# Half of the transposes of x move from TensorE to VectorE

## What was changed

VectorE transposes in 32x32 blocks. From batch 3 on it makes two of the four banks of transposed x, from a second copy of the columns 0 to 255 of x. That copy is loaded so that each group of 32 partitions holds the blocks that belong there: four DMAs a batch, in runs of RUN = 64 floats. The copies lie in `u_rows`, which is free once U is turned. Since a bank holds every second channel of the first 256, all that is indexed by channel (W_dec, b_dec, affine weights, weight, V) is read with a stride of 2 for the first two tiles, through `cols` and `dec_mixed`. The bias of the styles is turned by four matmuls with a column of ones. TensorE keeps the other two banks, and all four of batches 0 to 2.

```diff
+    QUADS = P // 32
+    DT = 2
+    RUN = 32 * DT
+    FIRST_TURNED = 3
...
+        def cols(rows, c):
+            if c >= DT:
+                return rows[:, c * P:(c + 1) * P]
+            return rows[:, c:c + (P - 1) * DT + 1:DT]
...
+        BLOCKS = TT * QUADS * RUN
+        x_blocks = [u_rows[:, n * BLOCKS:(n + 1) * BLOCKS].rearrange("p (t q j) -> p t q j", t=TT, q=QUADS)
+                    for n in range(2)]
...
+        blocks_v = x.rearrange("b (q r t) c -> b r t q c", q=QUADS, r=32)
...
+                    eng.dma_start(dec_mixed(q, m), dec_v[:, m, DT * CHUNK_ENDS[q]:DT * CHUNK_ENDS[q + 1]])\
                         .then_inc(dec_loaded[q % DEC_BUFS][m], 16)
+                    if DT < CT:
+                        eng.dma_start(dec[q % DEC_BUFS][:, m, DT:CT, 0:CHUNK_ENDS[q + 1] - CHUNK_ENDS[q]],
+                                      dec_whole[:, m, :, CHUNK_ENDS[q]:CHUNK_ENDS[q + 1]])\
+                            .then_inc(dec_loaded[q % DEC_BUFS][m], 16)
+
+            def load_blocks(b):
+                for a in range(QUADS):
+                    eng.dma_start(x_blocks[b % 2][a * 32:(a + 1) * 32, :, :, :],
+                                  blocks_v[b][:, :, :, a * RUN:(a + 1) * RUN]).then_inc(blocks_loaded[b % 2], 16)
...
+            eng.wait_ge(u_turned, U_BANKS)
+            load_blocks(FIRST_TURNED)
+            load_blocks(FIRST_TURNED + 1)
...
             def step(b, last=False):
                 half, n = b % 2, b - EARLY
+                if FIRST_TURNED <= b < B - 2:
+
+                    eng.wait_ge(xt_turned, DT * (b - FIRST_TURNED + 1))
+                    load_blocks(b + 2)
                 if b + 2 < B:
...
+            def turn_x(b):
+
+                eng.wait_ge(blocks_loaded[b % 2], 16 * QUADS * ((b - FIRST_TURNED) // 2 + 1))
+                for c in range(DT):
+
+                    eng.wait_ge(xm_lo_done, CT * (b - 1) + c + 1)
+                    eng.transpose(xt_ps[:, c, :].rearrange("p (n r) -> p n r", r=32),
+                                  x_blocks[b % 2][:, :, :, c::DT].rearrange("p t q j -> p (t q) j"))\
+                        .then_inc(xt_turned, 1)
+
             def step(b, last=False):
+                if FIRST_TURNED <= b + 1 < B:
+                    turn_x(b + 1)
                 make_x1(b, 2)
                 scale_y(b, 0)
                 make_x1(b, 3)
...
-                for c in range(CT):
+                for c in range(0 if b < FIRST_TURNED else DT, CT):
...
                         last = eng.matmul(xt_ps[:, c, t * P:(t + 1) * P],
-                                          (source or x_in[b % 2])[:, t, c * P:(c + 1) * P],
+                                          cols((source or x_in[b % 2])[:, t, :], c),
                                           ident[:, :], is_transpose=True, start=t == 0, stop=False,
                                           skip_group_check=True)
...
-                    eng.matmul(xt_ps[:, c, :], v_stat[0:RANKS, c * P:(c + 1) * P], h_stack[0:RANKS, :], start=False,
+                    eng.matmul(xt_ps[:, c, :], cols(v_stat[0:RANKS, :], c), h_stack[0:RANKS, :], start=False,
                                stop=True, skip_group_check=True).then_inc(x1_done, 1)
```

More of the change, by code:

```diff
@@ L72, in build @@
         cond_rows = sb("cond_rows", [B, MU])
-        affb_rows = sb("affb_rows", [CT, P])
+        affb_rows = sb("affb_rows", [1, C])
         cond_t = sb("cond_t", [P, MT, BG])
@@ L163, in build @@
         xt_kept = sem("xt_kept")
+        blocks_loaded = [sem(f"blocks_loaded{n}") for n in range(2)]
+        xt_turned = sem("xt_turned")
         h_done = sem("h_done")
@@ L201, in build, with dec_mixed @@
         dec_v = w_dec.rearrange("(m p) n -> p m n", p=P)
-        dec_tiles = dec_v[:, :, 0:C * K].rearrange("p m (t n) -> p m t n", t=CT)
+        blocks_v = x.rearrange("b (q r t) c -> b r t q c", q=QUADS, r=32)
+        dec_whole = dec_v[:, :, DT * P * K:C * K].rearrange("p m (t n) -> p m t n", n=TILE_COLS)
+        bdec_whole = b_dec[DT * P * K:C * K].rearrange("(t p k) -> p t k", p=P, k=K)
+        bdec_mixed = b_dec[0:DT * P * K].rearrange("(p i k) -> p i k", i=DT, k=K)
+        def dec_mixed(q, m):
+            return dec[q % DEC_BUFS][:, m, 0:DT, :].rearrange("p i n -> p (i n)")[:, 0:DT * (CHUNK_ENDS[q + 1] - CHUNK_ENDS[q])]
         def run_steps(eng, step):
@@ L222, in load_dec @@
                 for m in range(MT):
-                    eng.dma_start(dec[q % DEC_BUFS][:, m, :, 0:CHUNK_ENDS[q + 1] - CHUNK_ENDS[q]],
-                                  dec_tiles[:, m, :, CHUNK_ENDS[q]:CHUNK_ENDS[q + 1]])\
+                    eng.dma_start(dec_mixed(q, m), dec_v[:, m, DT * CHUNK_ENDS[q]:DT * CHUNK_ENDS[q + 1]])\
                         .then_inc(dec_loaded[q % DEC_BUFS][m], 16)
+                    if DT < CT:
[6 more added lines that the diff above has]
+                                  blocks_v[b][:, :, :, a * RUN:(a + 1) * RUN]).then_inc(blocks_loaded[b % 2], 16)
             eng.dma_start(cond_rows[:, :], cond).then_inc(cond_loaded, 16)
@@ L318, in _ @@
         def _(eng):
-            eng.dma_start(affb_rows[:, :], affine_b.rearrange("(t p) -> t p", p=P)).then_inc(affb_loaded, 16)
+            eng.dma_start(affb_rows[:, :], affine_b.rearrange("(a c) -> a c", a=1)).then_inc(affb_loaded, 16)
             eng.dma_start(dec_last[:, :, :], dec_v[:, :, C * K:(C + 1) * K]).then_inc(last_loaded, 16)
@@ L335, in _ @@
                 eng.dma_start(v_raw[g * GR:g * GR + K, :], v_mat).then_inc(v_loaded, 16)
-            eng.dma_start(bdec_col[:, :, :], b_dec[0:C * K].rearrange("(t p k) -> p t k", p=P, k=K))\
-                .then_inc(bdec_loaded, 16)
+            eng.dma_start(bdec_col[:, 0:DT, :], bdec_mixed).then_inc(bdec_loaded, 16)
+            if DT < CT:
+                eng.dma_start(bdec_col[:, DT:CT, :], bdec_whole).then_inc(bdec_loaded, 16)
             for m in range(MT):
@@ L352, in keep_xt @@
                 for c in tiles:
-                    eng.wait_ge(xt_done, CT * b + c + 1)
+                    if b < FIRST_TURNED:
+                        eng.wait_ge(xt_done, CT * b + c + 1)
+                    elif c < DT:
+                        eng.wait_ge(xt_turned, DT * (b - FIRST_TURNED) + c + 1)
+                    else:
+                        eng.wait_ge(xt_done, CT * FIRST_TURNED + (CT - DT) * (b - FIRST_TURNED) + c - DT + 1)
                     eng.activation(xt_at(b, c), xt_ps[:, c, :], ACT.Identity).then_inc(xt_kept, 1)
@@ L563, in _ @@
             eng.wait_ge(zeroed, 6)
-            eng.wait_ge(bdec_loaded, 16)
+            eng.wait_ge(bdec_loaded, 16 * (2 if DT < CT else 1))
             for n, k0 in enumerate(range(0, K, KB)):
@@ L757, in _ @@
             eng.wait_ge(affb_loaded, 16)
-            eng.transpose(h_ps[:, MT * B:MT * B + CT], affb_rows[:, :], ident[0:CT, 0:CT])\
-                .then_inc(setup_pe, 1)
+            eng.wait_ge(zeroed, 4)
+            for c in range(CT):
+                last = eng.matmul(h_ps[:, MT * B + c:MT * B + c + 1], cols(affb_rows[:, :], c), ones[:, 0:1], start=True,
+                                  stop=True)
+            last.then_inc(setup_pe, 1)
             def make_u(q):
-                cols = CHUNK_ENDS[q + 1] - CHUNK_ENDS[q]
+                width = CHUNK_ENDS[q + 1] - CHUNK_ENDS[q]
                 for m in range(MT):
-                    eng.wait_ge(dec_loaded[q % DEC_BUFS][m], 16 * (q // DEC_BUFS + 1))
+                    eng.wait_ge(dec_loaded[q % DEC_BUFS][m], 16 * (2 if DT < CT else 1) * (q // DEC_BUFS + 1))
                     for t in range(CT):
-                        last = eng.matmul(y_ps[q % 2][t * BG:(t + 1) * BG, 0:cols], cond_t[:, m, :],
-                                          dec[q % DEC_BUFS][:, m, t, 0:cols], start=m == 0, stop=m == MT - 1,
+                        rows = dec[q % DEC_BUFS][:, m, t, 0:width] if t >= DT else \
+                            dec_mixed(q, m).rearrange("p (c i k) -> p i c k", i=DT, k=K)[:, t]
+                        last = eng.matmul(y_ps[q % 2][t * BG:(t + 1) * BG, 0:width], cond_t[:, m, :], rows, start=m == 0, stop=m == MT - 1,
                                           tile_position=(0, t * BG))
@@ L783, in _ @@
                 for o in range(CT):
-                    last = eng.transpose(xt_ps[:, c, o * P:(o + 1) * P], weight_rows[:, o, c * P:(c + 1) * P],
+                    last = eng.transpose(xt_ps[:, c, o * P:(o + 1) * P], cols(weight_rows[:, o, :], c),
                                          ident[:, :])
@@ L790, in _ @@
                 for m in range(MT):
-                    last = eng.matmul(r_ps[:, c * B:(c + 1) * B], affine_t[:, m, c * P:(c + 1) * P],
+                    last = eng.matmul(r_ps[:, c * B:(c + 1) * B], cols(affine_t[:, m, :], c),
                                       cond_t[:, m, 0:B], start=m == 0, stop=m == MT - 1)
@@ L945, in _ @@
             for c in range(CT):
-                last = eng.transpose(r_ps[:, c * P:(c + 1) * P], v_raw[:, c * P:(c + 1) * P], ident[:, :])
```

(1 more changed line is left out.)

## The computation

```python
def _L0_cond_ref(x, mu, W_dec, b_dec, V):          # K = 30
    U = (mu @ W_dec + b_dec).reshape(B, IN_DIM + 1, K)
    param = jnp.einsum('bik,kj->bij', U, V)
    weight = param[:, :-1, :]
    bias = param[:, -1, :]
    out = jnp.einsum('bsd,bde->bse', x, weight)
    return out + bias[:, None, :]

def _L1_cond_ref(x, w, weight, bias, affine_w, affine_b):
    styles = w @ (affine_w * gain).T + affine_b
    ws = weight[None, :, :] * styles[:, None, :]
    dcoefs = jax.lax.rsqrt(jnp.sum(ws * ws, axis=2) + 1e-08)
    xm = x * styles[:, None, :]
    y = jnp.einsum('blc,oc->blo', xm, weight)
    y = y * dcoefs[:, None, :]
    return jnp.clip(y + bias, -CLAMP, CLAMP)

x = x + _L0_cond_ref(x, cond, W_dec, b_dec, V)
x = x + _L1_cond_ref(x, cond, weight, bias, affine_w, affine_b)
```

## Where the time went without the edit

| | |
|---|---|
| median of 3 runs | 312.39 us (311.68 to 313.2) |
| the profiled execution's own time | 312.65 us |
| its span | 310.9 us |
| TensorE busy | 294.6 us, 95% |
| VectorE busy | 213.0 us, 69% |
| GpSimd busy | 167.7 us, 54% |
| ScalarE busy | 124.4 us, 40% |
| DMA, mean over the span | 188 GB/s, 19660 packets |

### Profiler output for the unedited kernel

How to read it: one execution, slowest core, us unless ns; L and a number is a source line. 1 busy time by engine, 2 the same in 40 slices (tenths; PEclk the granted TensorE clock), 3 DMA queues, 4 the chain that set the end, 5 groups by cost and what they waited for, 6 DMA issues and landing times.

```text
span 310.9 us, 4981 instructions
## 1 busy us (share of the span) xinstructions
PE 294.6 (95%) x1931; PEld 228.2 (73%) x1931; DVE 213.0 (69%) x361; ACT 124.4 (40%) x243; POOL 167.7 (54%) x141
## 2 busy tenths in 40 slices
PE   3699999999999999999999999999999999999991
PEld 2675456597778787878887787878787778878881
DVE  0325202077768697988787878889796958686796
ACT  3565416256352433343535344252424243535300
POOL 4000000379655656675848576666758585747540
PEclk9999999999999999999999999999999999999997
DMA  6999999991152715334351917061433744433033
GB/s 159 340 381 390 385 401 384 395 365 42 28 122 95 270 36 173 133 130 149 111 187 43 375 58 272 34 235 71 156 148 138 284 148 171 158 138 152 2 157 114
DMA packets 19660, 58.52 MB, mean 188 GB/s; under 512 B 2536, under 2 KB 11836, under 8 KB 15668
## 3 DMA queue, kind: packets, MB, share of 16 engines
q1 hardware_dynamic: 18640, 57.86, 52.0%
q10 hardware_dynamic: 996, 0.34, 0.7%
HBM read 40.99 MB, written 16.81 MB: 186 GB/s over the span
## 4 chain that ended last, share of the span: by engine, by line
PE 75%; DMA 10%; DVE 8%; issue 2%; POOL 2%; SPq 1%; ACT 0%; DVEq 0%; POOLq 0%
PE y_ps L884 14%; PE y_ps L886 13%; PE y_ps L885 13%; PE xt_ps L808 9%; DMA dec<-in_L_cond_W_dec_dram 5%; PE h_ps L827 4%; PE y_ps L768 3%; PE xt_ps L836 3%; DMA x_in<-in_L_cond_weight_dram 3%; DMA x_in<-in_x_dram 3%; DVE xm_lo L493 2%; PE r_ps L849 2%; PE h_ps L849 2%; DVE y L520 2%; PE xt_ps L884 1%
## 5 line engine op out<-in xcount | busy, mean ns | idle before, releaser
L708 POOL TENSOR_TENSOR x<-x,y 128x512 f32<-128x512 f32 x52 | 67.7, 1305 | 53.5 <-DVE y L526 53.5
L884 PE MATMUL y_ps<-w_hi,xm_hi 128*128 128x512 f32 x224 | 91.3, 408 | 0.4 <-DVE xm_lo L493 0.4
L886 PE MATMUL y_ps<-w_hi,xm_lo 128*128 128x512 f32 x224 | 88.5, 395 | 0.0
L885 PE MATMUL y_ps<-w_lo,xm_hi 128*128 128x512 f32 x224 | 88.4, 395 | 0.0
L701 POOL TENSOR_TENSOR y<-y,bias_all 128x512 f32<-128x512 f32 x52 | 68.1, 1314 | 20.5 <-DVE y L520 20.5
L526 DVE TENSOR_SCALAR y<-y 128x512 f32<-128x512 f32 x52 | 43.1, 835 | 28.1 <-POOL y L701 28.0
L355 ACT ACTIVATE xt<-xt_ps 128x512 f32<-128x512 f32 x60 | 31.7, 604 | 73.1 <-PE xt_ps L808 73.1
L493 DVE SCALAR_TENSOR_TENSOR xm_lo<-xt_ps,tab_all,xm_hi 128x512 fp32r<-128x512 f32 x64 | 43.8, 744 | 20.4 <-ACT xm_hi L372 19.1
L884 PEld LDWEIGHTS y_ps<-w_hi,xm_hi 128*128 128x128 f32 x224 | 42.1, 188 | 12.4 <-issue 2.8
L886 PEld LDWEIGHTS y_ps<-w_hi,xm_lo 128*128 128x128 f32 x224 | 42.0, 188 | 10.3
L885 PEld LDWEIGHTS y_ps<-w_lo,xm_hi 128*128 128x128 f32 x224 | 42.2, 189 | 8.9
(11 more groups left out here) (131 smaller groups left out, 306.1 us busy)
## 6 DMA issues: line engine op xcount, KB each, us to landing
x_in<-in_x_dram SPq DMA_DIRECT2D x15, 1024.0 KB, 7.3
dec<-in_L_cond_W_dec_dram SPq DMA_DIRECT2D x14, 1020.0 KB, 14.8
out_dram<-x SPq DMA_DIRECT2D x13, 1024.0 KB, 4.8
d_all<-d_dram SPq DMA_DIRECT2D x16, 256.0 KB, 3.2
dec<-in_L_cond_W_dec_dram SPq DMA_DIRECT2D x2, 540.0 KB, 12.5
x_in<-in_L_cond_weight_dram SPq DMA_DIRECT2D x1, 1024.0 KB, 8.8
x<-in_x_dram SPq DMA_DIRECT2D x1, 1024.0 KB, 12.2
dec<-in_x_dram SPq DMA_DIRECT2D x1, 1024.0 KB, 6.5
```

The lines of the kernel that those rows point to most:

```text
L708: eng.tensor_tensor(x1[half][:, t, :], x1[half][:, t, :], y[:, t, :], ALU.add).then_inc(out_ready, 1)
L884: eng.matmul(bank, xm_hi[half][:, c, toks], w_hi[:, c, :], start=c == 0, stop=False)
L885: eng.matmul(bank, xm_hi[half][:, c, toks], w_lo[:, c, :], start=False, stop=False)
L886: last = eng.matmul(bank, xm_lo[half][:, c, toks], w_hi[:, c, :], start=False, stop=c == CT - 1)
```

## A guess before measuring

The prediction took TensorE to bound the kernel in the steady part. It summed 312.4 us less 4 (relief at TensorE) plus 6 (second load) to about 314 us, range 304 to 326, with chance 0.50 for slower.

## Timing with the edit

Run time went up by 2.7%.

The changed kernel takes 323.59 us in the median of four runs (318.96 to 324.25), the kernel before 312.42 us on the same chip. The ratio is 1.0271, with a 95% interval of 1.0179 to 1.0363: slower, by some 2 to 4%.

A forecast was written before the change was run, and what follows sets the result against it.

The forecast's parts named there:

- TensorE's relief: 8 of 16 transposes leave TensorE in 13 batches: 0.86 us a batch, 11 us at most, 0 to 4 us expected back.
- The stated reason: VectorE's two transposes, ahead of the last additions of x, delay the product, losing 0.7 to 0.8 of 0.86 us a batch.
- TensorE sets the pace in the steady part: From 180 to 200 us TensorE, busy in all 20 us, sets the pace; VectorE is busy in 16.67.
- The second load costs 0 to 1 us a batch, 6 us in all: Extra 0.5 MB a batch, issued ahead of the load of x, makes x late: half a microsecond at the middle.
- The price of small runs: Second load's 2,048 runs of 256 bytes a batch: 4.5 us at 35 ns a packet, or 1.7 us at the 1 MB pace.
- The strongest rival: VectorE's idle 3.3 of 20 us absorbs its transposes, x lands in time: 307 us; chance of faster 0.31.

## Afterwards

### Why the prediction was right in its direction and too small in its size

**Main cause.** The kernel got slower because the added load of half a megabyte a batch was issued between the store of a batch and the load of the next x (and, for its first two batches, in a row ahead of the loads that the queue had sent earlier before), and x came late. With that load taken out, and everything else of the change kept, the kernel took 308.05 us against 323.59 us; with that load alone and all transposes on TensorE it took 321.17 us; the kernel before took 312 to 313 us.

**TensorE's relief is at most 11 us, and 0 to 4 us of it come back.** The size held, nearly: 8 transposes less in 13 batches, with nothing in their place, gave 308.79 us against 313.31, a gain of 1.4% or 4.4 us. The stated reason held for one batch only. The prediction said that VectorE's 1.3 us would push the last addition of x from 182.45 to 183.75 us and so eat 0.7 to 0.8 of 0.86 us in every batch. VectorE's transposes measured 0.702 us each, 1.4 us a batch, near the estimate. In batch 12 all of the relief is indeed lost with them (15.07 us from store to store, 14.28 with the transposes left out and none on VectorE, 14.97 before the change), but at batches 2, 3 and 13 the whole 0.9 us comes back with them too. In batches 4 to 11 nothing comes back either way: something else sets a period of 16.9 us there whatever TensorE has to do. The stores stood 16.94 us apart before, 16.92 in the changed kernel and 16.91 with half of TensorE's transposes left out. By the chain of work it is a ring of VectorE and GpSimd (scale, bias, clip, add, and the leftover tile); no run shortened the ring, so that it is the ring stays argued. The kernel without the second load took 308.05 us with VectorE's transposes in it, no more than the 308.79 us with none, but that comparison flatters them: by the traces 2.0 us of its gain come from a first stage that ended earlier (68.17 against 70.17 us), where W_dec is read in another way. That this reading is the reason was not tested by itself. From there to the end the kernel with VectorE's transposes takes 0.7 us more than the one with none.

**TensorE sets the pace in the steady part.** This step failed. That TensorE was busy in all of the 20 us from 180 to 200 was read as TensorE setting the pace. In the same trace of the kernel before, the stores stood 16.9 us apart while TensorE's transposes of x came every 16.5 us until 163.81 and every 16.8 to 16.9 us from there on; in the chain of the work that ended last they stand as

```profile
147.32 1.75 PE xt_ps L808 x16
...
163.81 1.75 PE xt_ps L808 x16
...
197.50 1.75 PE xt_ps L808 x16
...
214.41 1.75 PE xt_ps L808 x16
```

TensorE ran ahead of the stores until it had to keep their pace. That was there to be read beforehand.

**The second load costs 0 to 1 us a batch, 6 us in all.** This is the term that was mis-sized. It measured 15.5 us by the medians (323.59 less 308.05) and 13.6 us by the ratios (1.0271 over 0.9837, 4.4%, uncertain by some 3 us). The load of x was reckoned to land at 196.4 to 199.2 us and to be wanted at about 196.5. The later end of that is 2.7 us late in every batch, and the prediction left it out without a reason. In the ordinary batches that did no harm: waits of 1.5 and 2.0 us cost nothing there, as the ring had that much to spare. What failed was taking every batch to be alike, with half a microsecond each. The trace shows three places. The first is up to the store of batch 3. There SyncE's queue waited for U until 68.23 us and then was held for 6.24 us by eight DMAs; the loads behind them, which had gone out at 62.08 to 65.67 before the change, went out at 74.52 to 76.22, and x of batch 4 was issued at 94.30 us, where the kernel without the second load issued it at 88.19. By the store of batch 3 the changed kernel is 8 us behind that one, and about 6.2 of them arose after the first of the eight DMAs. The others are 3 us at the batch whose burst also stores a leftover batch, and 6 us at the other such batch. There TensorE stood still 3.85 and 4.83 us. After the first of these waits it also ran at a mean clock of 0.68 from 188.7 to 194 us, which the prediction had not counted: 5.3 us times 0.32, or 1.7 us of full-speed work, lost.

**The price of small runs.** The prediction set 4.5 us (35 ns a packet) against 1.7 us (by bytes) a batch. With the same bytes in runs of 4 KB the kernel still took 315.58 us. So by the ratios the small runs are 5 us and the half megabyte in that place is 9 us of the loss. The Trainium skill, page "DMA: Bandwidth & Descriptors", section "Why small descriptors are slow (HBM only)", gives a fixed cost for each packet, 27% for one of 256 bytes on trn2. The 5 us point the same way, though no run here isolates the cost of one packet.

**The other side.** The strongest rival was that VectorE's idle time takes its transposes in and x lands in time, for 307 us. Its first half is what happened in all batches but one, and with the load out of the way 308.05 us is what came, 2 us of it from the first stage. With the small packets issued between the bursts, where the DMA engines stood idle before (0.00 busy from 162.0 to 164.9 us in that kernel's trace), the shortest execution shows no cost after batch 3; the kernel took 315.74 us in the median. What the longer of those runs lose, about 3 us, stays open. That kernel kept the eight early DMAs and moved the others, and by batch 3 it still was 5.2 us behind the one without the second load, 4.3 of them arisen after the first of the eight; so most of the first step comes with the early eight, and how the rest divides stays open, since no run moved the early ones alone.

### What to carry to other kernels

An engine that is busy without a gap need not set the pace: compare the period of the last stage with that of the busy engine, and if the last stage is the slower, look for its ring before work is moved. A load that is wanted early is made late by what is issued with it, so put added traffic into the gap between bursts, and ask what the queue looks like in the batches that differ from the rest, not in the mean one. And time the new instructions and the new bytes apart: here the instructions cost under 1 us and the bytes about 14.

### What the runs showed of the hardware that was not expected

VectorE's 32x32 transpose of 128x512 float32 from SBUF into PSUM, with a stride of 2 in its source, took 0.702 us in the median (0.680 to 0.726), the pace of a plain addition of that shape (0.68 us). Four DMAs of 128 KB held SyncE's queue for 3.57 us with runs of 256 bytes in the ordinary batches of the changed kernel and for 2.92 us with runs of 4 KB, although the latter have a sixteenth of the runs; issued between bursts, the small ones took 2.63 us. So most of that time was not set by the number of runs there. Eight of them in a row ahead of the leftover loads took 6.24 us with the small runs and 3.58 us with the long ones, so in that place the runs did count.
